# A four-layer graph network on one core: the first weight and its two attention vectors loaded behind the edges, the other parameters awaited at the end of the build

**Trace summary.** One profiled execution on the slowest core, in us unless ns is written; L12 is line 12 of the kernel. 1 busy time (PEld: TensorE's weight loads), 2 busy tenths in 40 slices (PEclk: granted clock), 3 DMA queues, 4 the chain that ended last, 5 costly groups with the idle time before them and its releaser, 6 DMA issues.

```text
span 6143.1 us, 57856 instructions
## 1 busy us (share of the span) xinstructions
PE 3264.6 (53%) x17251; PEld 1781.1 (29%) x17252; DVE 3419.6 (56%) x4001; ACT 1743.9 (28%) x2410; POOL 3514.1 (57%) x2519
## 2 busy tenths in 40 slices
PE   1322222222214658776335887699999944444444
PEld 0222122112211222222333222244454423333333
DVE  5576766766756988997898899711101051111111
ACT  0000000000003448887444888700101151000001
POOL 0277777777777888888888860000000006777775
PEclk6555555555557777888655779899999975555555
DMA  9422222222227963333896333377677642222222
GB/s 411 136 1 1 1 1 1 1 1 1 1 1 273 350 209 89 99 83 85 293 318 201 90 96 86 92 268 277 225 257 246 234 146 75 52 52 52 52 52 50
DMA packets 448447, 760.76 MB, mean 124 GB/s; under 512 B 273523, under 2 KB 354666, under 8 KB 408678
## 3 DMA queue, kind: packets, MB, share of 16 engines
q1 hardware_dynamic: 278372, 702.23, 33.8%
q0 software_dynamic: 163840, 54.71, 9.6%
q10 hardware_dynamic: 6146, 2.68, 0.2%
HBM read 552.67 MB, written 187.47 MB: 120 GB/s over the span
## 4 chain that ended last, share of the span: by engine, by line
PE 24%; issue 20%; POOL 19%; DVE 14%; DMA 12%; ACT 3%; SPq 1%; POOLq 1%; DVEq 0%; ACTq 0%
PE PS L651 20%; POOL edge_weight_and_count L594 14%; POOL tiles L625 6%; DVE tiles L1522 5%; DVE feature_major L1468 4%; DMA tiles<-edge_weight_and_count 4%; DVE tiles L1515 3%; DMA edge_weight_and_count<-weight_and_count,target 3%; DMA tiles<-message_table,gather_index 2%; DMA copies_then_records<-edge_count 2%; PE PS L844 1%; PE PS L773 1%; PE PS L963 1%; DMA message_table<-tiles 1%; ACT copies_then_records L1093 1%
## 5 line engine op out<-in xcount | busy, mean ns | idle before, releaser
L625 POOL DMA_INDIRECT tiles<-message_table,gather_index x808 | 775.0, 959 | 1676.9 <-DMA message_table<-tiles 1430.9
L594 POOL DMA_INDIRECT edge_weight_and_count<-weight_and_count,target x784 | 1241.3, 1583 | 622.6 <-issue 255.8
L614 POOL DMA_INDIRECT sorted_edges<-record_slot,place_slot x784 | 1390.2, 1773 | 276.8 <-issue 230.5
L651 PE MATMUL PS<-tiles 128*64 128x392 f32 (+1 forms) x3200 | 754.8, 601 | 246.1 <-DVE tiles L1522 243.2
L695 PE MATMUL PS<-consts,key_slot 128*128 128x128 f32 x798 | 195.6, 422 | 1200.7 <-DVE target L1352 1197.2
L651 PE MATMUL PS<-tiles,node_major 128*128 128x448 f32 (+1 forms) x2100 | 812.6, 547 | 10.8 <-ACT node_major L1024 10.7
L963 PE MATMUL PS<-tiles 128*128 128x128 f32 x1616 | 491.6, 460 | 538.4 <-DMA tiles<-message_table,gather_index 538.4
L1522 DVE SCALAR_TENSOR_TENSOR tiles<-tiles,copies_then_records 128x1568 f32<-128x1568 f32 (+1 forms) x400 | 703.0, 1785 | 113.3 <-ACT tiles L1127 97.7
L1468 DVE SCALAR_TENSOR_TENSOR feature_major<-tiles,s,feature_major 128x1600 f32<-128x1600 f32 (+3 forms) x384 | 679.6, 1844 | 37.9 <-ACT tiles L1080 37.7
L1682 DVE TENSOR_TENSOR tiles<-lane_row,edges 128x1024 f32<-128x1024 f32 x101 | 123.6, 1226 | 877.2 <-PE PS L963 871.6
L963 PEld LDWEIGHTS PS<-tiles 128*128 128x128 f32 x1616 | 374.7, 322 | 655.8 <-issue 655.8
(11 more groups left out here) (253 smaller groups left out, 3016.9 us busy)
## 6 DMA issues: line engine op xcount, KB each, us to landing
tiles<-edge_weight_turned SPq DMA_DIRECT2D x72, 1568.0 KB, 6.9
tiles<-edge_count SPq DMA_DIRECT2D x72, 1568.0 KB, 7.9
tiles<-edge_weight_and_count SPq DMA_DIRECT2D x48, 1600.0 KB, 8.7
edge_weight_and_count<-feature_major SPq DMA_DIRECT2D x48, 1568.0 KB, 39.3
copies_then_records<-edge_count SPq DMA_DIRECT2D x192, 392.0 KB, 3.2
tiles<-edge_weight_and_count SPq DMA_DIRECT2D x48, 1536.0 KB, 8.9
edge_weight_turned<-copies_then_records SPq DMA_DIRECT2D x48, 768.0 KB, 4.8
edge_count<-copies_then_records SPq DMA_DIRECT2D x24, 800.0 KB, 4.6
```

Of the source, the lines that this page charges most:

```text
L594: nc.gpsimd.indirect_dma_start(out=edge_d, out_offset=bass.IndirectOffsetOnAxis(ap=idx[:, s, a:a + 1], axis=0), in_=pay[:, s, a, :], in_of ...
L614: nc.gpsimd.indirect_dma_start(out=rec_d, out_offset=bass.IndirectOffsetOnAxis(ap=place_slot[:, s, a:a + 1], axis=0), in_=rec_slot[:, s, a ...
L625: nc.gpsimd.indirect_dma_start(out=msg[:, s, a, :], out_offset=None, in_=table_d, in_offset=bass.IndirectOffsetOnAxis(ap=gs[:, s, a:a + 1] ...
L651: return nc.tensor.matmul(out_ap, lhsT, rhs, start=start, stop=stop)
```

**Timings so far.**

| what | value |
|---|---|
| median of 3 runs | 6097.74 us |
| the three runs | 6093.89, 6097.74, 6148.96 us |
| the profiled execution, its own time | 6144.82 us |
| its span, first to last instruction | 6143.1 us |
| mean granted TensorE clock | 0.680 of full speed |
| busy over the span: PE, DVE, ACT, POOL | 53%, 56%, 28%, 57% |
| moved by DMA | 760.76 MB, 124 GB/s on average |

**Reference program.**

```python
h = relu(layernorm(x)); x = x + two_attention_layers(h, W1, a_src1, a_dst1, b1, W2, a_src2, ...)
h = relu(layernorm(x)); x = x + three_lanczos_steps(h, edge_weight, weights)
h = relu(layernorm(x)); x = x + three_mean_aggregations(h, ...)
h = relu(layernorm(x)); x = x + typed_messages(h, edge_type, ...)

# the first attention layer begins with
g = (h @ W1).reshape(-1, 4, 32)
al_src = einsum('nhc,hc->nh', g, a_src1)
al_dst = einsum('nhc,hc->nh', g, a_dst1)
```

**Change tried.** The 40 transfers are split in two. W1, `as1` and `ad1` are issued by ACT right behind the edges, on a semaphore of their own, `first_params`. The other 37 keep their place and their order. PE and DVE wait for `first_params` where they waited for `params`, and PE, DVE and ACT each get a wait for the 37 behind the build.

```diff
-        n_loads = len(loads) + len(vec) + 3 + 3
+        first_loads, first_vec = loads[:1], vec[:2]
+        loads, vec = loads[1:], vec[2:]
+        n_first, n_loads = len(first_loads) + len(first_vec), len(loads) + len(vec) + 3 + 3
...
                     mm(SM[:, 480:480 + NT], ones_m, totals[:, :]).then_inc(S("bucket_sums"), 1)
-                    pe.wait_ge(S("params"), 16 * n_loads)
+                    pe.wait_ge(S("first_params"), 16 * n_first)
...
                     edge_results_read(build_s)
+                    pe.wait_ge(S("params"), 16 * n_loads)

                     halves(pe, degree)
...
                 act.dma_start(wF[part, 0:n], eweight[rng].rearrange("(p c) -> p c", c=n)).then_inc(S("edges_loaded"), 16)
+            for n, a in first_loads:
+                act.dma_start(mat(n), a).then_inc(S("first_params"), 16)
+            for n, a in first_vec:
+                act.dma_start(col(n), a.rearrange("h c -> (h c)").rearrange("(p o) -> p o", o=1)).then_inc(S("first_params"), 16)
             act.wait_ge(S("consts_made"), 1)
             layer_norm(0)
             for n, a in loads:
...
                     steps(act, GB, build)
+                    act.wait_ge(S("params"), 16 * n_loads)
...
             signal("keys_made")
-            dve.wait_ge(S("params"), 16 * n_loads)
+            dve.wait_ge(S("first_params"), 16 * n_first)
...
                     place_edges()
+                    dve.wait_ge(S("params"), 16 * n_loads)
```

**Predicted.** POOL's build was taken as the bound, set by its first add. ACT's queue end at 149.2, copies to 153.1, plus 52.6 and 1.0 gave 206.7 instead of 254.74: 48.0 us off 6097.74, about 6050 us; range 6030 to 6103.

**After the run.** The kernel now needs 0.64% less time.

| what | before | after |
|---|---|---|
| median of 20 runs each | 6102.86 us | 6068.48 us |
| least and most | 6067.99 to 6148.96 | 6029.47 to 6109.21 |
| ratio after to before, 95% interval | | 0.9936 (0.9914 to 0.9958) |
| profiled execution, its own time | 6144.82 us | 6109.21 us |
| first scattered add of the build | 254.74 us | 211.13 us |

The ratio is worth 39 us (26 to 53) of 6102.86. The forecast was 48 us for the time and 206.7 us for the first add; the first add came at 211.1, 43.6 us earlier than before, inside the bound given for it (205.8 to 213.0).

What follows compares the result with a forecast made beforehand.

Steps and rivals of the forecast that it cites:

- POOL's first add sets the build, and the build the rest: POOL paces the build from 254.7 to 1873.6 us; an earlier first add moves the last add and later program equally.
- Rival D: Build steps between DVE and POOL settle longer: up to 165 us over 55 steps; at half, 6132 us; chance 0.05.
- ACT's issue queue is next: ACT's seven copies wait behind its parameter issues, 3.82 us each; three fewer end the queue 11.5 us earlier, at 149.2.
- The clearing is the other gate: POOL also waits for the clearing's last transfer, landing at 204.8 us, so no first add before 205.8; gain at most 48.9.
- Seven copies: ACT's seven copies out of PSUM, back to back after its issues: 3.78 us plus 0.1, ending at 153.1 us.
- The clock in the 52.6 us: PE's clock between ACT's last copy and the first addresses: effect taken as 0, first add bounded 205.8 to 213.0 us.
- the bound of +6.3: Most that half clock could add before the first addresses, over small products, key turns and transposes: 6.3 us.
- The late waits cost nothing: PE, DVE and ACT reach the added waits behind the build, past 1800 us; parameters land at about 181: no cost.
- The time: Whole kernel: 48.0 us off the 6097.74 median gives 6049.7, say 6050 us, 0.79% faster; chance 0.70.
- A: The front transfers delay ACT's other 37, queue ending at 160.7 again: first add 218.2, gain 36.5, time 6061; chance 0.10.
- B: DVE's whole 74.7 us wait for the last parameter goes: first add at 180, time 6023 us; chance 0.03.
- C: Spread between runs, 6094 to 6149 us, cancels the gain later in the span: 6097, no change; chance 0.12.

Runs made afterwards that it cites:

- the first experiment: The changed kernel with the other 37 transfers issued by SP behind the clearing, not by ACT: first add at 204.64 us, median 6059.59 us, ratio 0.9922.

**Why the prediction was right, and where it was off.**

*POOL's first add sets the build, and the build the rest.* Right. In ten more profiles with first adds from 204.0 to 244.9 us, first to last add took 1616 to 1619 us, and in the earlier trace rows 1618.9. Rival D, a longer build step, falls with it.

*ACT's issue queue is next.* Right, and to the microsecond: 149.2 forecast, 149.23 measured. The price of an issue, 3.82 us, held: the split without the move, with all 40 behind the layer norm, ended its queue at 160.47, and 37 ended it at 149.23, 3.75 us for each of the three. The Trainium skill (DMA: Bandwidth & Descriptors, "Issuing engines are not separate DMA queues") says that the time to initiate a transfer is usually small beside the transfer. With issues that cost next to nothing ACT would have been free at 60 us; the trace does not agree.

*The clearing is the other gate.* Right: it stood 0.9 us ahead of ACT's gate in the sum, did not decide here (landing at 205.4, first add at 211.1), and decided in the first experiment, where the first add came 1.1 us after the last landing.

*Seven copies.* 3.16 us for 3.88: 0.7 better than the sum.

*The clock in the 52.6 us.* This is the term that was mis-sized: "I take 0", measured +5.1 (58.6 - 53.5 from the first small product to the first add), inside the bound of +6.3; with the copies' 0.7 it makes the 4.4 us between 206.7 and 211.1. That the bound held is partly luck, as its parts did not: the 50 small products took 10.70 us, where the bound had 9.1 for all of them at half clock (0.182 each, from a stretch of 2 us), and the transposes grew by 0.5 of the 3.1 allowed. The reason given was that the clock would rise within some 10 us of work and the two would partly cancel. It did not rise before the transposes, and over the first key turns (171 to 174 us) it was 0.50 again. The rise read from the product was carried over to the small products, and the trace of before had the row against it: 205 to 207 us, PE busy throughout, clock 0.50. The Trainium skill (TensorE: Matmul & The Clock Gate, "Why this matters for your kernels") says that idle gaps between bursts of matmuls send the array back to its lower clock. The 0.50 behind the pause agrees with it, and it was the better guide here: with the lower clock throughout, the sum was 41.7 us, and the first add gave 43.6. The 0.50 at 205 to 207 us, with PE busy without a break, is a fall that no gap explains.

*The late waits cost nothing.* Right.

*The time.* 43.6 us at the first add, 43.2 at the last, 35.6 between the two profiled executions, 39 by the ratio, whose interval of 26 to 53 holds 43.6 and 48. It holds A's 36.5 as well, so it is the first add that tells the forecast from A, not the time. Of the 8 us between 43.6 and 35.6, 7 are in the two attention stages (1253.9 us together after, 1246.9 before), whose lengths differ from run to run by more than that (the last section). The forecast of 6050 us lies 18 below the median after: 5 because three runs gave 6097.74 for the kernel before and 20 gave 6102.86, the rest because the medians differ by 34. The prediction held that less than 1% can hardly be told from no change. With 20 runs a side 0.64% could: the interval ends at 0.9958.

The rivals: A (ACT's queue gains nothing) falls, since the queue began at 40.89 as before. B (all 74.7 us) falls, its first add at 180 being 31 us too early; the first experiment shows that even with ACT out of the way 25 of the 74.7 stay behind the clearing. C, that the spread hides the gain, holds only for single runs.

**What to carry to other kernels.**

Before counting a long wait as gain, ask what stands in the same lists ahead of the work that the wait releases: an engine that issues many transfers while the DMA engines are full may pay for them (here 3.8 us each from the tenth on), and its compute instructions queue behind them. Transfers that nothing needs soon are better issued by an engine that computes nothing, behind the traffic that fills the DMA engines; here that moved the first add by another 6.5 us. And a stretch that is moved to a place behind a pause of PE should be priced at the lower clock, by rows of instructions of its own shape.

**What the runs showed of the hardware that was not expected.**

*A busy PE at half clock.* PE was busy without a break from 156 to 163 us, with the small products, and the clock stood at 0.50. In the run with 84 extra matmuls it was at 1.00 from 120 to 181 us, while those ran, and at 0.60 from 184 to 189.5, with PE still busy without a break:

```profile
120.00:181.00 61.00, 61.00 (x163) 30.80 (x162) 0.00 (x0) 3.16 (x7) 0.00 (x0) 1.00 1.02 424
184.00:189.50 5.50, 5.50 (x33) 5.45 (x32) 0.00 (x0) 0.00 (x0) 0.00 (x0) 0.60 1.02 436
```

*Nearly all of the spread between executions lies in two stages.* Over eleven profiles of this study, by the timelines: build 1616 to 1619 us, from there to the first attention 398 to 400, between the two attention stages 444 to 449, behind the second 2177 to 2180. The first attention stage took 578 to 637 us, the second 578 to 637. Two stretches with the same instructions, the second stage of the kernel after and the first of the run with 84 extra matmuls ahead of the build:

```profile
3294.50:3927.70 633.20, 498.63 (x2000) 139.59 (x2000) 549.70 (x421) 521.15 (x618) 300.08 (x148) 0.79 0.36 92
```

```profile
2255.10:2832.90 577.80, 402.38 (x2000) 122.77 (x2000) 547.25 (x422) 520.80 (x619) 523.82 (x169) 0.95 0.39 100
```

DVE and ACT are as busy in both, and POOL, with other work of its own, is busier in the shorter one; PE is busy 499 us at clock 0.79 and 402 at 0.95. So the length goes with PE's clock, and it does so over all 16 stages of the kernels without extra matmuls in them, from 578 us at 0.95 over 605 to 609 at 0.86 to 0.87 to 633 at 0.79. That is a connection and no test of the cause. What makes the clock rise or fall from one execution to the next stays open: extra work raised it and narrowed the spread to a third, and gained nothing. For a change of 40 us this means that one execution on each side says little, and that the start of one instruction in the timeline says a great deal.
